# Graph attention over an 8192 x 8192 adjacency: size and layout of the streamed transfers, and the place of the output rows

## What was changed

The adjacency is laid out in DRAM as one long row for each partition (with a pad of 2,176 words at its end), and comes in pieces of three chunks, 3 MB or 24 KB a partition, into a ring of three slots; the last four chunks come as pieces of two, one and one. A piece no longer ends where a tile ends. The pool of SBUF is rearranged: x_turn shares its memory with agg and expd, and y_out is gone. The normed rows are written over the tile's rows of x in x_all, and all stores are issued after the last adjacency piece: one of 52 tiles (26 KB a partition), and seven of the remaining batches.

```diff
--- before.py
+++ after.py
@@ -27,8 +27,8 @@
     NG = NT // TG
     DC = 2
     DJ = NT // DC
-    DS = CH // DC
-    RA = 4
+    SC = 3
+    RA = 3
     RM = 4
     WB = 16
     WJ = P // WB
@@ -67,6 +67,10 @@
 
     before = [max((k for k in range(n) if shares(n, k)), default=-1) for n in range(NB)]
 
+    NC = NT * CH
+    pieces = [(k, SC) for k in range(0, NC - 4, SC)] + [(NC - 4, 2), (NC - 2, 1), (NC - 1, 1)]
+    piece_of = [m for m, (first, some) in enumerate(pieces) for _ in range(some)]
+
     WF = 3
     fills = [(j, min(WF, NT - j)) for j in range(0, NT, WF)]
 
@@ -77,11 +81,13 @@
         def sem(name):
             return ctx.enter_context(nc.semaphore(name))
 
-        adj_ring = sb("adj_ring", [P, RA, DJ, P], I32)
+        adj_ring = sb("adj_ring", [P, RA, SC * CJ, P], I32)
         mask_ring = sb("mask_ring", [P, RM, CJ, P], BF16)
         vals = sb("vals", [P, NT, FX])
         x_all = sb("x_all", [P, NT, F])
-        x_turn = sb("x_turn", [P, 4, WF * P])
+        parts = sb("parts", [P, 2, 2, TG, F])
+        x_turn = parts.rearrange("p a b t f -> p (a b t f)")[:, 0:4 * WF * P].rearrange("p (k n) -> p k n", k=4)
+        agg, expd = parts[:, 0], parts[:, 1]
         mean_row = sb("mean_row", [1, FX])
         w_ext = sb("w_ext", [P, FX])
         w_tr = sb("w_tr", [P, F])
@@ -156,8 +162,6 @@
         wide = sb("wide", [1, 1], I32)
         den = sb("den", [P, 2, TG, 1])
         rden = sb("rden", [P, 2, TG, 1])
-        agg = sb("agg", [P, 2, TG, F])
-        expd = sb("expd", [P, 2, TG, F])
         res = sb("res", [P, 2, TG, F])
         stats = sb("stats", [P, 2, TG, 6])
         moments = sb("moments", [P, 2, TG, 2])
@@ -168,7 +172,6 @@
         msum = sb("msum", [P, 1, 1])
         vsum = sb("vsum", [P, 1, 1])
         mean = sb("mean", [P, 1, 1])
-        y_out = sb("y_out", [P, 2, TG, F])
         psum = ctx.enter_context(nc.psum_tensor("psum", [P, 8, 512], F32))
         table = nc.dram_tensor("table", [N + 1, FX], F32, kind="Internal").ap()
         table_rows = table[0:N].rearrange("(p t) f -> p t f", t=NT)
@@ -237,8 +240,7 @@
         s_sd = sem("s_sd")
         s_rstd = sem("s_rstd")
         s_y = sem("s_y")
-        s_adj_last = sem("s_adj_last")
-        s_out = [sem(f"s_out{k}") for k in range(2)]
+        s_out = sem("s_out")
         s_fin = sem("s_fin")
         s_ft = sem("s_ft")
         s_flag = sem("s_flag")
@@ -289,10 +293,6 @@
 
         def wh_bank(k):
             return 4 + k % 4
-
-        def out_stores(n):
-
-            return sum(1 for k in range(n) if group[k] % 2 == group[n] % 2 and group[k] < group[n])
 
         def list_bank(n):
 
@@ -317,37 +317,28 @@
 
         @block.sync
         def _(sp):
-            def store(n):
-                sp.wait_ge(s_y, n + 1)
-                sp.dma_start(out_rows[:, batches[n][0]:batches[n][-1] + 1, :], y_out[:, group[n] % 2, local[n], :]
-                             ).then_inc(s_out[group[n] % 2], 16)
-
             sp.dma_start(w_tr[:, :], w_t).then_inc(s_small, 16)
             sp.dma_start(a_sb[:, :], a_t).then_inc(s_small, 16)
             sp.dma_start(w_ext[:, 0:F], w).then_inc(s_small, 16)
             for r in range(XD):
                 sp.dma_start(x_all[:, r * XC:(r + 1) * XC], x_rows[:, r * XC:(r + 1) * XC]).then_inc(s_xt[r], 16)
-            for m in range(NT * DC):
-                slot = m % RA
+            for m, (first, some) in enumerate(pieces):
                 if m >= RA:
-                    sp.wait_ge(s_mask, DS * (m - RA + 1))
-                if m < NT * DC - 1:
-                    sp.dma_start(adj_ring[:, slot].rearrange("p q i -> p (q i)"), adj_t[m]).then_inc(s_adj[slot], 16)
-                else:
-                    sp.dma_start(adj_ring[:, slot, 0:CJ].rearrange("p q i -> p (q i)"), adj_t[m][:, 0:CJ * P]
-                                 ).then_inc(s_adj[slot], 16)
-                    sp.dma_start(adj_ring[:, slot, CJ:DJ].rearrange("p q i -> p (q i)"), adj_t[m][:, CJ * P:DJ * P]
-                                 ).then_inc(s_adj_last, 16)
-                for b in range(FOURS - 1):
-                    if m == DC * (latest[b] + 9) + RA:
-                        store(b)
-            for n in range(FOURS - 1, NB):
-                store(n)
+                    sp.wait_ge(s_mask, pieces[m - RA + 1][0])
+                sp.dma_start(adj_ring[:, m % RA, 0:some * CJ].rearrange("p q i -> p (q i)"),
+                             adj_t[:, first * CJ * P:(first + some) * CJ * P]).then_inc(s_adj[m % RA], 16)
+            sp.wait_ge(s_y, FOURS)
+            sp.dma_start(out_rows[:, 0:TG * FOURS, :], x_all[:, 0:TG * FOURS, :]).then_inc(s_out, 16)
+            for n in range(FOURS, NB):
+                tiles = slice(batches[n][0], batches[n][-1] + 1)
+                sp.wait_ge(s_y, n + 1)
+                sp.dma_start(out_rows[:, tiles, :], x_all[:, tiles, :]).then_inc(s_out, 16)
 
             sp.wait_ge(s_flag, 1)
...
@@ -427,15 +417,13 @@
         @block.scalar
         def _(act):
             def sign(n):
-                m = n // DS
-                if n == NT * CH - 1:
-                    act.wait_ge(s_adj_last, 16)
-                else:
-                    act.wait_ge(s_adj[m % RA], m // RA * 16 + 16)
+                m = piece_of[n]
+                q = (n - pieces[m][0]) * CJ
+                act.wait_ge(s_adj[m % RA], m // RA * 16 + 16)
                 if n >= RM:
                     act.wait_ge(s_pack, n - RM + 1)
                 nc.scalar.activation(mask_ring[:, n % RM].rearrange("p q i -> p (q i)"),
-                                     adj_ring[:, m % RA, n % DS * CJ:(n % DS + 1) * CJ].rearrange("p q i -> p (q i)"),
+                                     adj_ring[:, m % RA, q:q + CJ].rearrange("p q i -> p (q i)"),
                                      ACT.Sign, bias=half[:, :]).then_inc(s_mask, 1)
 
             def elu(n):
@@ -799,10 +786,8 @@
                 dve.wait_ge(s_sd, n + 1)
                 nc.vector.reciprocal(rstd[:, g2, ts, :], sdev[:, g2, ts, :]).then_inc(s_rstd, 1)
                 dve.wait_ge(s_rstd, n + 1)
-                if out_stores(n):
-                    dve.wait_ge(s_out[g2], 16 * out_stores(n))
                 for t in range(ts.start, ts.stop):
-                    op = nc.vector.tensor_scalar(y_out[:, g2, t, :], res[:, g2, t, :], moments[:, g2, t, 0:1],
+                    op = nc.vector.tensor_scalar(x_all[:, TG * group[n] + t, :], res[:, g2, t, :], moments[:, g2, t, 0:1],
                                                  rstd[:, g2, t, 0:1], ALU.subtract, ALU.mult)
                 op.then_inc(s_y, 1)
 
@@ -1211,11 +1197,12 @@
     x = np.ascontiguousarray(x)
     adj = np.asarray(adj)
     w = np.ascontiguousarray(L0_gnn_W)
-    tiles, chunks = 64, 2
-
-    adj_t = adj.reshape(128, tiles, 128, chunks, tiles // chunks).transpose(1, 3, 2, 4, 0)
+    tiles = 64
+
+    adj_t = np.zeros((128, tiles * 8192 + 2176), np.int32)
+    adj_t[:, 0:tiles * 8192] = adj.reshape(128, tiles, 128, tiles).transpose(2, 1, 3, 0).reshape(128, -1)
     arrays = {
-        "adj_t": np.ascontiguousarray(adj_t).reshape(tiles * chunks, 128, -1),
+        "adj_t": adj_t,
         "x_t": np.ascontiguousarray(x.reshape(128, tiles, 128).transpose(2, 1, 0)).reshape(128, -1),
         "x": x,
         "w": w,
...
```

More of the change, by code:

```diff
@@ L253, in gat_norm @@
         c_xt = sem("c_xt")
+        c_xin = sem("c_xin")
         c_wh = sem("c_wh")
@@ L281, in gat_norm @@
          c_tedge) = (c_tiles[:, k, :] for k in range(13))
+        g_y = spare[:, 18 * P:19 * P]
         c_sums = spare[:, 13 * P:13 * P + FV].rearrange("p (t f) -> p t f", t=1)
@@ L350, in _ @@
                 sp.wait_ge(s_fin, 1)
+                sp.dma_start(x_all[:, :, :], x_rows).then_inc(c_xin, 16)
                 sp.dma_start(c_xtile, x_t[:, 0:P]).then_inc(c_xt, 16)
@@ L359, in _ @@
                         with sp.Fori(0, DC) as c:
-                            sp.dma_start(adj_ring[:, 0].rearrange("p q i -> p (q i)"),
-                                         adj_t[bass.ds(g * DC + c, 1)].rearrange("o p n -> (o p) n")
-                                         ).then_inc(c_adj, 16)
+                            sp.dma_start(adj_ring[:, 0, 0:DJ].rearrange("p q i -> p (q i)"),
+                                         adj_t[:, bass.ds((g * DC + c) * DJ * P, DJ * P)]).then_inc(c_adj, 16)
                             sp.wait_ge(c_seen, (g * 2 + sweep) * DC + c + 1)
@@ L365, in _ @@
                     sp.wait_ge(c_y, g + 1)
-                    sp.dma_start(out_rows[:, bass.ds(g, 1), :].rearrange("p o f -> p (o f)"), y_out[:, 0, 0, :]
+                    sp.dma_start(out_rows[:, bass.ds(g, 1), :].rearrange("p o f -> p (o f)"), g_y
                                  ).then_inc(c_out, 16)
@@ L507, in _ @@
             sqrt_var(NB - 1)
-            for k in range(2):
-                act.wait_ge(s_out[k], 16 * sum(1 for n in range(NB) if group[n] % 2 == k))
+            act.wait_ge(s_out, 16 * (1 + NB - FOURS))
             act.sem_inc(s_fin, 1)
```

(3 more changed lines are left out.)

## The program it belongs to

```python
def _L0_gnn_ref(adj, h, W, a):          # h = x: 8192 x 128, adj: 8192 x 8192 int32, 0 or 1
    Wh = h @ W
    Wh1 = Wh @ a[:OUT_F, :]
    Wh2 = Wh @ a[OUT_F:, :]
    e = jax.nn.leaky_relu(Wh1 + Wh2.T, ALPHA)
    attention = jnp.where(adj > 0, e, jnp.float32(NEG_FILL))
    attention = jax.nn.softmax(attention, axis=1)
    h_prime = attention @ Wh
    return jax.nn.elu(h_prime)

def reference(x, adj, L0_gnn_W, L0_gnn_a):
    x = _layernorm(x + _L0_gnn_ref(adj, x, L0_gnn_W, L0_gnn_a), axis=-1)
    return x
```

## Where the time went without the edit

| what | value |
|---|---|
| time, median of 3 runs (lowest to highest) | 780.64 us (780.35 to 781.46) |
| the profiled execution: its own time, its span | 781.93 us, 779.8 us |
| busy share: ScalarE, VectorE, GpSimd, TensorE | 76%, 57%, 54%, 47% |
| DMA queue of SyncE: packets, MB, share of 16 engines | 23040, 276.97, 86.7% |
| DMA queue of the gathers and of the table: the same | 12896, 21.54, 7.9% |
| HBM over the span | 393 GB/s |
| first and last mask on ScalarE start at | 23.1 us and 737.6 us |

### One profiled run, no edit

The page is one execution under the profiler, slowest core; times in us unless marked ns, Lnnn a source line. Parts: engine busy times, 40 slices in busy tenths (PEclk is TensorE's granted clock), DMA queues, the critical chain, the costliest instruction groups (busy, mean ns, idle before and its releaser), DMA issues. The chain is left out here.

```text
span 779.8 us, 16446 instructions
## 1 busy us (share of the span) xinstructions
PE 368.0 (47%) x6364; PEld 320.2 (41%) x6364; DVE 443.3 (57%) x1774; ACT 589.8 (76%) x485; POOL 418.1 (54%) x403
## 2 busy tenths in 40 slices
PE   5932323537362542737264463726345372666422
PEld 5821213426262431726153352615244262565422
DVE  4593326373554828264563737455382766777694
ACT  2895567776969878796978878696977869699923
POOL 1010567647273765727375573737466477756570
PEclk9955555756556575655656565655656575665656
DMA  8999999999999999999999999999999999999610
GB/s 345 426 403 427 419 404 411 404 420 405 419 408 411 418 401 418 408 411 410 408 412 403 408 404 415 408 411 406 405 403 404 402 409 403 406 394 405 238 29 24
DMA packets 36016, 299.58 MB, mean 384 GB/s; under 512 B 9434, under 2 KB 11498, under 8 KB 18912
## 3 DMA queue, kind: packets, MB, share of 16 engines
q1 hardware_dynamic: 23040, 276.97, 86.7%
q0 software_dynamic: 12896, 21.54, 7.9%
HBM read 298.32 MB, written 8.45 MB: 393 GB/s over the span
## 5 line engine op out<-in xcount | busy, mean ns | idle before, releaser
L437 ACT ACTIVATE mask_ring<-adj_ring,half 128x2048 bf16<-128x2048 int32 x256 | 498.1, 1999 | 144.2 <-DMA adj_ring<-adj_t 142.4
L409 POOL DMA_INDIRECT vals<-table,nbr_i x320 | 347.7, 1087 | 273.3 <-DVE nbr_i L652 151.8
L1070 PE MATMUL psum<-pack,mask_ring 128*128 128x8 bf16 x4096 | 147.2, 169 | 364.4 <-ACT mask_ring L437 364.3
L1070 PEld LDWEIGHTS psum<-pack,mask_ring 128*128 128x128 bf16 x4096 | 129.8, 103 | 404.5 <-ACT mask_ring L437 397.5
L1101 PE MATMUL psum<-vals,ident 128*128 128x129 f32 x640 | 124.3, 362 | 3.8 <-DVE vals L752 2.7
L1101 PEld LDWEIGHTS psum<-vals,ident 128*128 128x128 f32 x640 | 112.0, 266 | 4.1 <-DVE vals L752 4.1
L598 DVE MAX8 word<-psum 128x8 f32<-128x512 f32 x64 | 44.6, 697 | 119.7 <-PE psum L1070 119.7
L415 POOL DMA_INDIRECT vals<-table,over_i x64 | 64.6, 1009 | 21.5 <-issue 18.9
L773 DVE TENSOR_SCALAR den<-psum 128x4 f32<-128x4 f32 (+2 forms) x20 | 3.1, 154 | 80.8 <-PE psum L1104 80.8
L752 DVE TENSOR_TENSOR vals<-vals,wgt 128x2580 f32<-128x2580 f32 (+2 forms) x20 | 46.3, 2313 | 0.7
L603 DVE MAX8 word<-left 128x8 f32<-128x512 f32 x64 | 44.5, 695 | 2.2
(11 more groups left out here) (130 smaller groups left out, 480.0 us busy)
## 6 DMA issues: line engine op xcount, KB each, us to landing
adj_ring<-adj_t SPq DMA_DIRECT2D x127, 2048.0 KB
vals<-table,nbr_i POOLq DMA_INDIRECT x320
table<-vals POOLq DMA_DIRECT2D x4, 1040.0 KB, 20.6
x_all<-x SPq DMA_DIRECT2D x8, 512.0 KB, 6.6
out<-y_out SPq DMA_DIRECT2D x13, 256.0 KB, 16.9
adj_ring<-adj_t SPq DMA_DIRECT2D x2, 1024.0 KB, 17.3
vals<-table,over_i POOLq DMA_INDIRECT x64, 6.8
out<-y_out SPq DMA_DIRECT2D x5, 128.0 KB, 6.0
```

Source lines behind the costliest of these rows:

```text
L409: nc.gpsimd.indirect_dma_start(out=found[:, k, t, s, :], out_offset=None, in_=table, in_offset=bass.IndirectOffsetOnAxis(ap=nbr_i[:, k, t, ...
L437: nc.scalar.activation(mask_ring[:, n % RM].rearrange("p q i -> p (q i)"), adj_ring[:, m % RA, n % DS * CJ:(n % DS + 1) * CJ].rearrange("p ...
L1070: op = nc.tensor.matmul(psum[:, it % 4, at:at + WJ], mask_ring[:, n % RM, q, :], pack[:, :], start=False, stop=True, skip_group_check=True)
```

## Measured

Change in run time: +0.9%.

The changed kernel took 788.68 us in the median of 5 runs (786.27 to 790.11), the kernel before 781.46 us in 5 runs; the ratio is 1.009 with a 95% interval of 1.0069 to 1.0112. The change made the kernel slower by 0.9%. The profiled execution took 787.15 us, with a span of 785.1 us.

What follows compares the result with a forecast made beforehand. The prediction took the DMA engines to bound the kernel until about 737 us, followed by a tail of some 40 us. Its terms, -7.7 - 2.0 + 1.5 - 1.0 = -9.2 us, gave 771.4 us, range 764 to 779 us.

Steps and rivals of the forecast that it cites:

- longer rows in fewer packets: In the adjacency stream: rows of 24 KB need a third fewer packets, estimated to gain 1 us.
- Stores out of the stream: In the adjacency stream: twelve 256 KB stores move behind the last piece, so the last adjacency chunk lands 7.7 us sooner.
- The wait for y_out: In the tail: VectorE's 5.2 us wait for an old store to give y_out back goes, counted as 2 us gained.
- GpSimd's back-to-back gathers: In the tail: GpSimd gathers until 739.9, then waits only 1.95 us for VectorE, so not all 5.2 us is won.
- The pieces that end behind a tile's end: At the stream's end: a piece ends one chunk (2.6 us) behind tile 61, whose list feeds the last gathers; 1.5 us lost.
- The named way to a slower kernel: In the stream: slower reads of rows 2.1 MB apart, or a ring of three running dry; 3% lower rate, about 792 us.
- The chance of 0.10 for slower: Whole kernel: chance given to a slower result, beside 0.86 for faster and 0.04 for the same.

## Afterwards

### Why the prediction was wrong

**The forecast.** It was 771.4 us, 9.2 us faster than before, from four terms: -7.7 us for stores taken out of the stream, -2 us for a wait that goes from the tail, +1.5 us for pieces that end behind a tile's end, -1 us for longer rows in fewer packets. The kernel became 0.9% slower, 788.68 us beside 781.46 us.

**The main cause: the adjacency rows of 24 KB.** The step that failed is the last one, where longer rows were booked as a small gain of the stream alone (the 1 us had no row behind it) and their effect on the gathers was put at nothing. Stream and gathers share the DMA engines, which take the packets of the two queues in turn while both have work: from 232 to 244 us 302 packets of the stream and 294 of the gathers before the change, 205 and 207 after. A row is one packet, so rows of 24 KB instead of 16 KB leave the gathers two thirds of the turns. Four tiles need 768 gather packets. The stream brought 1,296 packets in that time before, stores included, and brings 768 now, so a backlog has nothing left to drain in. The gathers of over_i, the last four of each batch of four tiles, landed in 14.0 us instead of 6.8 in the median, 27.7 at most, and VectorE waited for them 79.0 us in 14 waits. Twelve of the waits are of at most 5.3 us, and the stream kept 409 GB/s from 200 to 600 us in spite of them. Two waits of 16.0 and 16.9 us were not hidden: they stopped the masks, the ring filled, and the stream fell to 274 GB/s from 157 to 177 us and to 126 GB/s from 687 to 707 us. The last mask began at 748.1 us instead of 737.6. The first of the two long waits has a second part by the same queue: the stores of the table in DRAM landed 9.6 us later than before, so the first gather began at 92.4 us instead of 83.0.

**What shows it.** With rows of 16 KB in a ring of four, and layout, stores and overwritten x as changed, the kernel took 772.04 us (ratio to before 0.9881), against 1.009 with rows of 24 KB in a ring of three. With the 24 KB pieces and their ring kept but each issued as two transfers with rows of 12 KB it took 776.79 us (0.9938), without a wait of VectorE for these gathers. And with rows of 23.5 KB and a second transfer of 512 B rows behind each, so that turns double while nearly all rows stay long, it took 778.04 us (0.9949), with 13,885 stream packets to 6,850. So it is the number of packets, far more than the length of each, that decides. By the ratios the 24 KB rows cost 1.009 / 0.9938 = 1.015, about 12 us, against rows of 12 KB in the same ring, and with their ring 1.009 / 0.9881 = 1.021, about 16.5 us, against rows of 16 KB in a ring of four.

**The Trainium skill on this.** "DMA: Bandwidth & Descriptors", section "Queues, rings and completion order", states the round-robin between queues at packet granularity. The one-for-one counts of short stretches agree, and the run with 512 B rows too.

**Stores out of the stream, -7.7 us.** Right in direction. With rows of 16 KB the last mask began at 733.8 us, 3.8 us earlier than the 737.6 us before, which is half of the term. The stream's rate from 200 to 600 us was 408 and 409 GB/s, with no stores in it after the change, so that adjacency bytes flowed about 1.2% faster. The tenth mask from the end began 5.7 us earlier (710.0 against 715.7 us), so part of the gain was lost again near the end, where the DMA share is 0.92 from 720 to 730 us and 0.99 before. Whether the single-chunk pieces at the end or ScalarE do that was not isolated. Beside rows of 24 KB the move was worth less: with y_out and the stores put back the ratio is 1.0134, without them 1.009, some 3 us. In the profiled executions all of that is the shorter tail of the next point: the last mask began at 745.7 us with the stores in the stream and at 748.1 us without. The stores' packets are turns for the gathers too, which fits VectorE's wait for over_i, 27.8 us with the stores in the stream and 79.0 us without.

**The wait for y_out, -2 us.** Right in mechanism, too small in size. From the start of the last mask to the end it took 42.2 us before, 37.0 us after, and 36.7 us with rows of 16 KB; with 24 KB rows and y_out put back it was 42.6 us, and VectorE waited for y_out again, 4.3 us. The whole of the 5.2 us that VectorE waited in the tail came off. The argument that GpSimd's back-to-back gathers would swallow most of it failed. The sum of the forecast, 771.4 us, is close to the 772.04 us of the run with 16 KB rows, but by luck: the first term was too large by about as much as this one was too small.

**The pieces that end behind a tile's end, +1.5 us.** Not seen as a cost of the tail: it is 37.0 us with pieces of three chunks and 36.7 us with two. With rows of 8 KB in both rings the ring of three gave 1.0017 and the ring of four 0.9994, so all that hangs on pieces and ring is there about 2 us, of which the piece's end is a part that no run separates.

**The named way to a slower kernel.** It gave 792 us, by a slower read of rows 2.1 MB apart or by a ring of three that runs dry when ScalarE is late. The time was near, the cause was not. The rows 2.1 MB apart are read at the old rate. ScalarE was late, but because it waited for VectorE, and VectorE for a gather; with the same ring and rows of 12 KB the stream has neither of the two holes. The chance of 0.10 for slower was too low: the profile of before showed gathers landing in 6.8 us at a DMA share of 1.01, in the same engines whose row length changed, and nothing in the sum asked what they would do.

**Left open.** With 16 KB rows in the ring of four the kernel took 772.04 us, and with the 24 KB pieces split so that no gather is late 776.79 and 778.04 us. How much of these 5 to 6 us is packet overhead and how much is the late issue of the last pieces was not separated. What set off the second long wait is not shown by a run either. The backlog is there all along: from 340 to 540 us the slowest gathers of over_i take 22.4 to 23.5 us, with waits of at most 5.3 us. But the wait that ends at 688.1 us is one for a batch of two tiles, the first of the smaller batches near the end. VectorE came to it at 671.2 us, only 10.8 us after its last gather of over_i was issued, and that gather took 27.7 us. That the smaller batch leaves less slack fits, but no run kept batches of four there.

### What to carry to other kernels

When a bulk stream keeps the DMA engines full, count packets for each queue: a small-transfer queue gets about one packet for each packet of the stream while it has work, so longer rows starve it even though the bytes are the same. Before making rows longer, compare the gathers' packets with the stream's for one period of the loop, and keep a margin (here 1,296 or 1,152 to 768 was safe, 768 to 768 was not). Equal counts over a long stretch prove nothing, since they follow what the program asks for; look at short ones, and whether the small queue ever runs empty. And a late gather costs little until an in-order engine that waits for it also holds the release of the stream's buffers.

### What the runs showed of the hardware

- With a full DMA and both queues at work, their packets came out one for one: 302 and 294 in 12 us with 16 KB rows, 205 and 207 with 24 KB rows.
- A hardware queue's transfer over 128 partitions counts as 144 packets, one for each row of 8, 16 or 24 KB alike, and 16 more: from 87 to 256 adjacency transfers queue q1 went from 15,264 to 39,600 packets, 169 x 144. With 16 KB rows 16,512 packets of 8 KB or more are left to the stream, 129 transfers x 128 rows.
- Rows of 8 KB instead of 16 KB in twice as many transfers cost 1.1% of the time (781.27 us, ratio 0.9994, against 772.04 us, ratio 0.9881); from 200 to 600 us 24 KB rows moved 409 GB/s, 16 KB rows 408 and 8 KB rows in the ring of three 403.
- A second transfer of 512 B rows behind each of 23.5 KB took the stall away: from 1.009 to 0.9949 of the time before.
